# Small attention products in bursts between wide products, in a group norm and windowed attention kernel

### What does this kernel compute?

```python
# x: (4, 32, 98, 384) float32; 12 heads of 32; attention runs over T = 32, for each of the 98 positions
def _L0_conv_ref(x, w_qkv, w_proj, b_proj):
    qkv = (x @ w_qkv.T).reshape(B, T, N, 3, H, hd)
    qkv = jnp.transpose(qkv, (3, 0, 4, 2, 1, 5))
    q, k, v = (qkv[0], qkv[1], qkv[2])
    attn = jnp.einsum('bhnqd,bhnkd->bhnqk', q, k) * scale
    causal_mask = jnp.triu(jnp.ones((T, T), dtype=bool), k=1)
    attn = jnp.where(causal_mask, -jnp.inf, attn)
    attn = jax.nn.softmax(attn, axis=-1)
    out = jnp.einsum('bhnqk,bhnkd->bhnqd', attn, v)
    out = jnp.transpose(out, (0, 3, 2, 1, 4)).reshape(B, T, N, C)
    return out @ w_proj.T + b_proj

x = x + _L0_conv_ref(_gn(x), w_qkv, w_proj, b_proj)   # _gn: group norm, 32 groups of 12 channels
```

### What was edited?

In the first six of the eight groups the small products no longer come ahead of the group's wide ones. They are cut into up to six bursts, three of scores and three of attends, each of two steps of a tile and a chunk: 16 products of the program, 32 instructions. One burst goes ahead of each of the three passes of the group's first product, and one ahead of each of the three passes of its second, so three wide matmuls stand between two bursts. Group 0 has no attends and so three bursts; group 1 has one tile of attends. The last two groups keep their order, but issue the same steps.

```diff
@@ -103,6 +103,8 @@
 KEPT_ORDER = [u for u in ORDER if u[0] != "y"]
 
 LAST_HALF = BLOCK_N[-1] // 2
+
+BURSTS = 6
 ACCS = 4
 OTS = 3
 
@@ -337,7 +339,13 @@
 
                 return pe.matmul(dst, weights[:, :, :].rearrange("p g e -> p (g e)"), src, **flags)
 
-            def product(unit):
+            def burst(g, n):
+
+                for tiles, step, at in ((SCORES[g], score, 2 * n), (ATTENDS[g], attend, 2 * n - 2 * KC)):
+                    for t, c in [(t, c) for t in tiles for c in range(KC)][max(at, 0):max(at + 2, 0)]:
+                        step(t, c)
+
+            def product(unit, group=None, first_burst=0):
                 kind, i, e = unit
                 spot = ORDER.index(unit)
                 if spot >= ACCS:
@@ -361,6 +369,8 @@
 
                     pe.wait_ge(fill_split, 1)
                 for s, (xi, wi) in enumerate(PASSES):
+                    if group is not None:
+                        burst(group, first_burst + s)
                     for k in range(KC):
                         if kind in "qkv":
 
@@ -378,40 +388,42 @@
                                            xs[xi][:, k, last - n:last], **flags)
                 mm.then_inc(acc_done, 1)
 
-            def score(t):
+            def score(t, c):
                 b, first, n = TILE[t]
-
-                pe.wait_ge(kept, kept_count(("q", b, KC - 1)))
-                wait(pe, masked, t // 2 * 2)
-                for c in range(KC):
-                    for q in range(n // T):
-                        for r in range(PAIR):
-                            at = slice(HALF * r, HALF * r + HALF)
-                            to = t % 2 * KC * HALF + c * HALF
-                            mm = pe.matmul(s_bank[T * q:T * q + T, r, to:to + HALF],
-                                           qT[b % 2][at, c, first + T * q:first + T * q + T],
-                                           k_pair[b % 2][at, c, first // T + q, :, :].rearrange("p s k -> p (s k)"),
-                                           start=True, stop=True, tile_position=(HALF * r, T * q))
-                mm.then_inc(scored, 1)
-
-            def attend(t):
+                if c == 0:
+
+                    pe.wait_ge(kept, kept_count(("q", b, KC - 1)))
+                    wait(pe, masked, t // 2 * 2)
+                for q in range(n // T):
+                    for r in range(PAIR):
+                        at = slice(HALF * r, HALF * r + HALF)
+                        to = t % 2 * KC * HALF + c * HALF
+                        mm = pe.matmul(s_bank[T * q:T * q + T, r, to:to + HALF],
+                                       qT[b % 2][at, c, first + T * q:first + T * q + T],
+                                       k_pair[b % 2][at, c, first // T + q, :, :].rearrange("p s k -> p (s k)"),
+                                       start=True, stop=True, tile_position=(HALF * r, T * q))
+                if c == KC - 1:
+                    mm.then_inc(scored, 1)
+
+            def attend(t, c):
                 n = TILE[t][2]
-
-                pe.wait_ge(p_ready, t + 1)
-
-                pe.wait_ge(v_biased, (t + 1) % TILES + 1)
-                wait(pe, o_split, (t - 1) // 2 * 2 + 1)
-                for c in range(KC):
-                    for h in range(HC):
-                        head = c * HC + h
-                        for r in range(max(1, n // HALF)):
-                            at, wide = slice(HALF * r, HALF * r + min(n, HALF)), min(n, HALF)
-                            to = t % 2 * KC * HALF + c * HALF
-                            mm = pe.matmul(o_bank[HD * h:HD * h + HD, r, to:to + wide],
-                                           v_of(t)[at, head * HD:(head + 1) * HD],
-                                           pT_pair[t % 2][at, head, :, :].rearrange("p s t -> p (s t)")[:, 0:wide],
-                                           start=True, stop=True, tile_position=(HALF * r, HD * h))
-                mm.then_inc(attended, 1)
+                if c == 0:
+
+                    pe.wait_ge(p_ready, t + 1)
+
+                    pe.wait_ge(v_biased, (t + 1) % TILES + 1)
+                    wait(pe, o_split, (t - 1) // 2 * 2 + 1)
+                for h in range(HC):
+                    head = c * HC + h
+                    for r in range(max(1, n // HALF)):
+                        at, wide = slice(HALF * r, HALF * r + min(n, HALF)), min(n, HALF)
+                        to = t % 2 * KC * HALF + c * HALF
+                        mm = pe.matmul(o_bank[HD * h:HD * h + HD, r, to:to + wide],
+                                       v_of(t)[at, head * HD:(head + 1) * HD],
+                                       pT_pair[t % 2][at, head, :, :].rearrange("p s t -> p (s t)")[:, 0:wide],
+                                       start=True, stop=True, tile_position=(HALF * r, HD * h))
+                if c == KC - 1:
+                    mm.then_inc(attended, 1)
 
             def keep_awake(steps, wide=C):
 
@@ -448,12 +460,13 @@
                 product(unit)
 
             for g in range(GROUPS):
-                for t in SCORES[g]:
-                    score(t)
-                for t in ATTENDS[g]:
-                    attend(t)
-                for unit in FILLS[g]:
-                    product(unit)
+
+                apart = g < GROUPS - 2
+                if not apart:
+                    for n in range(BURSTS):
+                        burst(g, n)
+                for n, unit in enumerate(FILLS[g]):
+                    product(unit, g if apart and n < 2 else None, 3 * n)
 
         @block.scalar
         def _(act):
```

### What did one profiled run look like?

How to read it: one execution, slowest core, us unless ns; L and a number is a source line. 1 busy time by engine, 2 the same in 40 slices (tenths; PEclk the granted TensorE clock), 3 DMA queues, 4 the chain that set the end, 5 groups by cost and what they waited for, 6 DMA issues and landing times.

```text
span 121.6 us, 3944 instructions; the slowest of 8 cores (120.5 to 121.6 us)
## 1 busy us (share of the span) xinstructions
PE 105.7 (87%) x1673; PEld 95.6 (79%) x1673; DVE 74.5 (61%) x162; ACT 58.6 (48%) x110; POOL 62.0 (51%) x68
## 2 busy tenths in 40 slices
PE   0010699999999999999999999999999999999990
PEld 0010358799989999888898889999999999887890
DVE  1066769488107920399165937982995699787542
ACT  4045699399553963347773533761741340320200
POOL 7859881500004970089349952990794289162000
PEclk9999999999999999999999999999999999999998
DMA  3999999950000000000000000000000000500464
GB/s 59 223 286 308 303 314 337 320 216 5 0 3 16 5 0 0 5 0 0 5 5 0 8 0 5 0 5 0 5 0 5 5 0 0 193 9 5 194 251 154
DMA packets 3521, 9.88 MB, mean 81 GB/s; under 512 B 528, under 2 KB 1456, under 8 KB 3504
## 3 DMA queue, kind: packets, MB, share of 16 engines
q1 hardware_dynamic: 3504, 9.64, 24.6%
HBM read 7.18 MB, written 2.41 MB: 79 GB/s over the span
## 4 chain that ended last, share of the span: by engine, by line
PE 85%; DMA 8%; DVE 2%; SPq 1%; POOL 0%; issue 0%; ACT 0%; DVEq 0%; ACTq 0%
PE acc L377 32%; PE acc L372 18%; PE acc L374 16%; DMA x_all<-in_x 8%; PE s_bank L391 6%; PE o_bank L410 6%; PE acc L419 5%; PE o_bank L338 2%; DVE raw L622 2%; SPq L306 1%; POOL rstd L772 0%; ACT w_hi L529 0%; DVE x_all L595 0%; DVE var L682 0%; DVEq L140 0%
## 5 line engine op out<-in xcount | busy, mean ns | idle before, releaser
L723 POOL TENSOR_TENSOR probs<-probs,peak 128x384 f32<-128x384 f32 (+1 forms) x13 | 10.8, 834 | 34.9 <-DVE peak L562 34.9
L730 POOL TENSOR_TENSOR p_pair<-probs,inv_pair 128x768 f32<-128x768 f32 (+1 forms) x13 | 19.3, 1483 | 2.2 <-DVE inv_pair L571 0.9
L560 DVE TENSOR_TENSOR probs<-s_bank,mask 128x384 f32<-128x384 f32 (+1 forms) x13 | 7.2, 552 | 21.0 <-PE s_bank L391 21.0
L377 PE MATMUL acc<-x_hi,w_hi 128*128 128x386 f32 (+3 forms) x72 | 17.1, 344 | 0.3 <-ACT w_hi L529 0.3
L377 PE MATMUL acc<-x_lo,w_hi 128*128 128x386 f32 (+3 forms) x72 | 16.9, 342 | 0.0
L377 PE MATMUL acc<-x_hi,w_lo 128*128 128x386 f32 (+3 forms) x72 | 16.9, 342 | 0.0
L485 ACT ACTIVATE k_pair<-acc,k_bias,parity 128x384 f32<-128x384 f32 (+2 forms) x24 | 14.7, 673 | 3.0 <-PE acc L377 2.7
L377 PEld LDWEIGHTS acc<-x_hi,w_hi 128*128 128x128 f32 x72 | 12.6, 189 | 1.2 <-issue 0.5
L377 PEld LDWEIGHTS acc<-x_lo,w_hi 128*128 128x128 f32 x72 | 12.7, 189 | 0.8
L377 PEld LDWEIGHTS acc<-x_hi,w_lo 128*128 128x128 f32 x72 | 12.6, 188 | 0.8
L736 POOL TENSOR_TENSOR x_all<-x_all,v_bias 128x384 f32<-128x384 f32 (+1 forms) x13 | 13.2, 1014 | 0.0
(11 more groups left out here) (80 smaller groups left out, 195.8 us busy)
## 6 DMA issues: line engine op xcount, KB each, us to landing
w_raw<-in_w SPq DMA_DIRECT2D x4, 576.0 KB, 14.6
x_all<-in_x SPq DMA_DIRECT2D x2, 576.0 KB, 6.6
out<-x_all SPq DMA_DIRECT2D x2, 576.0 KB, 3.8
x_all<-in_x SPq DMA_DIRECT2D x2, 512.0 KB, 11.5
x_all<-in_x SPq DMA_DIRECT2D x1, 768.0 KB, 9.6
x_all<-in_x SPq DMA_DIRECT2D x3, 256.0 KB, 12.4
out<-x_all SPq DMA_DIRECT2D x1, 768.0 KB, 3.5
x_all<-in_x SPq DMA_DIRECT2D x1, 432.0 KB, 10.5
```

The source lines that it names most:

```text
L377: mm = pe.matmul(dst, ws[wi][:, KINDS.index(kind), k, e * P:(e + 1) * P], xs[xi][:, k, last - n:last], **flags)
L723: pool.tensor_tensor(p, p, peak[0:n, t % 2, :].unsqueeze(2).to_broadcast([n, H, T]), ALU.subtract).then_inc(shifted, 1)
L730: pool.tensor_tensor(p_pair[t % 2][0:n], probs[t % 2][0:n].unsqueeze(2).to_broadcast([n, H, PAIR, T]), inv_pair[0:n, t % 2].unsqueeze(3).t ...
```

### How fast was the old version?

| | before |
|---|---|
| median of 3 runs | 123.48 us (123.22 to 123.98) |
| the profiled execution's own time | 123.33 us |
| its span on the slowest core | 121.6 us |
| PE busy | 105.7 us, 87%, 1673 instructions |
| VectorE, ScalarE, GpSimd busy | 74.5, 58.6, 62.0 us |
| granted TensorE clock, by core | 0.997 to 1.0 |
| chain that ended last | PE 85%, DMA 8%, VectorE 2% |
| in the chain: small products (scores, attends) | 6%, 6% |

### What was predicted before the run?

TensorE alone was taken to bound the kernel from 35 us on. 26 added switches cost 8.1 us, faster bursts give back 2.7, net 5.4, taken as 4.7 in all: 128.2 us, 80% range 124.8 to 130.6.

### Faster or slower?

Slower: a run takes 5.4% more time than it did.

The kernel after takes 130.21 us (130.08 to 130.42), the kernel before 123.4 us beside it; ratio 1.0543, 95% interval 1.0524 to 1.0562. That is 6.8 us slower; forecast were 128.2 us and a range of 124.8 to 130.6.

A forecast was written before the change was run, and what follows sets the result against it.

The forecast's parts named there:

- TensorE sets the end: From 35 us on TensorE alone bounds the kernel, so whatever is added to its instruction stream is added to the end.
- The price of a switch: Wide products to small ones and back on TensorE: 0.31 us each, 26 more of them, 8.1 us added.
- the pace inside a burst: Small instructions at 8.2 ns each against 10.9 on average: the 1008 cost 8.3 us, not 11.0; 2.7 us given back.
- the prediction's raw sum: Net growth of 5.4 us: 8.1 us for added switches less 2.7 us given back by the faster pace.
- Some of the exit cost may shrink after a short burst: Leaving small products for wide ones may partly be a long run's backlog; with this, 4.7 us was taken in all.
- Late attends: Attends end about 6.1 us into a group, not 2.3; the sixth group's late transpose may cost up to half a microsecond.
- The way to the other side: Three wide products refill TensorE's lagging instruction supply; 32 bursts take about 10 us, not 12.9: 120.8 us; faster by over 1% 0.12.

### Why was the prediction right, and where its terms were wrong?

The forecast was slower by 4.7 us, and the kernel became 6.8 us slower. **The main cause: the small products now interrupt the wide ones 32 times where they did so 6 times, and each change from 128 x 128 to 64 x 32 weights and back costs TensorE about 0.35 us beside the small products' own time. The six groups took 68.95 us before and 74.61 after, 5.66 us more; the other 1.0 us came from the attends' lateness.**

**TensorE sets the end, so added work there is added to the time.** This held through the six groups: the chain of waits there is TensorE's own work alone, before and after, and they grew by what the visits cost.

**The price of a switch, put at 0.31 us there and back, and the pace inside a burst, put at 8.2 ns an instruction: both nearly right.** The price of one visit over the wide products alone, from five kernels at full clock, is

| instructions in the visit | 2 | 32 | 64 | 96 | 192 |
|---|---|---|---|---|---|
| us | 0.42 | 0.59 | 1.01 | 1.37 | 2.41 |

By the starts of the products the fixed part is 0.35 us: 0.10 until the first small product starts, 0.15 from the last small start to the first wide one, 0.10 in the wide triple behind. The first 32 products start within 0.24 us, 7.7 ns apart; those behind them cost 13, 11 and 11 ns an instruction by the steps of the table. (The 0.42 us for two instructions hold 0.08 us between the two halves of one float32 product; they are no step of the same pace.) The prediction read the exit as what a run took over its mean pace, 0.11 us, a little short. Its pace came from 34 weight loads spread over 0.28 us, and the counts of loads active in tenths of a microsecond, in the kernel before, show that this was the wrong place to look:

```profile
60.60:60.70 0.10, 0.08 (x16) 1.00 0.00 0
60.70:60.80 0.10, 0.10 (x31) 1.00 0.00 0
60.80:60.90 0.10, 0.10 (x18) 1.00 0.00 0
60.90:61.00 0.10, 0.10 (x10) 1.00 0.00 0
```

The first load starts at 60.62 and lasts 0.106 us, so the 31 active before 60.80 are nearly all of the first 0.18 us, and only 3 more start up to 60.90. The loads start about 6 ns apart for some 33 and then fall behind; that their mean over 34, pause included, came near the 7.7 ns of the products is luck. A burst of 32 comes to 0.57 us by the prediction's terms, 0.31 + 32 x 0.0082, and to 0.59 by the measured ones, 0.35 + 31 x 0.0077. By the table the six groups should grow by 31 x 0.59 + 0.47 (the one burst of 16) less the 12.85 us of the six runs before (four of 192 instructions at 2.41, one of 144 at 1.89, and the first group's one of 96, which cost 1.32), 5.9 us; the prediction's raw sum was 5.4, measured were 5.66.

The Trainium skill, "TensorE: Matmul & The Clock Gate", the table at its head, gives TensorE's queue a depth of 64. 32 loads with their 32 products are 64 entries, and the change of pace behind the first 32 agrees with that; no run here shows the queue itself.

**"Some of the exit cost may shrink after a short burst": wrong.** Together with the allowance for late attends, which it outweighed, this took 0.7 us off the sum (5.4 to 4.7). The exit is the same 0.15 us, and the wide triple behind it the same 0.10 us longer, after 32 instructions as after 192. With one small float32 product added ahead of 29 wide units of the old kernel, each cost 0.42 us; with a float32r product of the wide ones' own weight shape and the same 64 columns 0.11 us; with the small shape in float32r 0.34 us. So it is the change of the weights' shape that costs most, and not a backlog. The Trainium skill, "TensorEngine Tiling (Array Packing)", Key Properties, says that "Changing tiling mode (not just tile) drains the TensorE". The traces agree: ahead of every burst the weight loader stands idle for 0.16 to 0.36 us, 0.25 in most, and behind it the first wide weights start to load only 0.15 us after the last small product started, while loads of equal shape go on under the products.

**Late attends, put at up to 0.5 us in the seventh group: the mechanism held, the size was off.** The second transpose of the sixth group ended 12.5 us into that group (111.15 less 98.67), as computed, and the seventh group's attends waited; the group's wide products began 1.79 us after its first score, in place of 1.50, 0.29 us. The prediction counted 1.8 us of slack in the kernel before, to the first attend (104.54 less 102.83 gives 1.7); only the second tile of attends reads this transpose, and it starts 0.6 us later (105.14), so the slack was 2.3 us and the wait the shorter. What was missed is VectorE's order: its adds, the next mask and a maximum stand ahead of the split of the attended values, so the late transpose pushed this split to 113.66 to 114.2, and the projection that needs it started at 114.29, after a hole of 0.58 us. The distance between this group's first wide unit and its second grew from 1.71 to 2.44 us, 0.73 us. With the sixth group alone put back to one run of scores and one of attends ahead of its wide products, the two distances were 1.51 and 1.70 us. With all attends of a group in one late run, and so five added runs in place of 26, the last stage was still 0.9 us longer: lateness does it, not the number of bursts. The forecast of 4.7 us lacks these 1.0 us, the 0.7 us taken off and 0.3 us of the price of the visits; with 0.1 us ahead of the first score that is the 6.8 us measured.

**The way to the other side, that three wide products let the instruction supply catch up: half true.** A faster start is there behind three wide products as behind 36, 7.7 ns in place of 11 to 13, and gives back about 4 ns x 32 = 0.12 us a visit. But a visit costs 0.35 us to make, which leaves about 0.23 us for each of the 26 added ones, 6.0 us where 5.66 were measured. The pace also reaches no further than 32 instructions: in bursts of 64 the second half took 13 ns each, and with 17 visits the kernel was still 3.8 us slower than with 6 (127.34 us), 0.6 to 0.9 of it a hole whose cause is open.

### What carries over to other kernels?

When small tiled products share TensorE with full-size ones, count the changes between the two shapes first, at 0.34 to 0.42 us a visit here, and keep the small ones in few long runs; the faster pace of a short burst pays back about 0.12 us of that. Price a switch by the last product's start on one side and the first's on the other, plus the slower triple behind it, and never by a run's mean pace or by the starts of weight loads. When work that others wait for is spread out in time, add the new lateness to the order of every engine behind it, up to the group that has no slack: a wait of 0.3 us there became 1.0.

### What did the runs show of the hardware?

A product of the same weight shape and type with 64 columns costs 0.11 us in a stream whose products of 384 columns cost 0.17, so short products are not cheap there either. Small float32 products start 7.7 ns apart for the first 32 after wide ones (their weight loads 5.8 to 6 ns), and 11 to 13 ns apart behind them. From the last small product's start to the first wide one's it is 0.15 us whether 1, 2, 32, 64, 96 or 192 instructions came before. In the kernel with bursts of 64 TensorE stood still for 0.6 to 0.9 us at one instruction of the fourth group on all eight cores, while none of the other kernels had a hole in its first six groups; its cause is open.
